# Expert gate and up products with the weights as the stationary operand, from a ring of copies; register loads spread out, one load of x issued later

### Which function is being tuned?

```python
x = x + cross_attention(layernorm(x), ctx)      # x: (2, 1024, 256), ctx: (2, 77, 256), 8 heads of 64
xt = layernorm(x).reshape(2048, 256)
gates = softmax(xt @ Wg.T)                      # 16 experts
scores, inds = top_k(gates, 2); scores /= scores.sum()
g = einsum('td,ehd->teh', xt, We_gate)          # hidden size 128 per expert
u = einsum('td,ehd->teh', xt, We_up)
y_all = einsum('teh,edh->ted', silu(g) * u, We_down)
y = sum over the two chosen experts of y_all * score
shared = (silu(xt @ Ws_gate.T) * (xt @ Ws_up.T)) @ Ws_down.T     # hidden size 512
x = x + y + sigmoid(xt @ Wsg.T) * shared
```

### What does the change do?

In the expert stage gate and up change sides: the weights (128x128 blocks) become the stationary operand and the 128 transposed rows the moving one, so that h comes out transposed. The transpose of h on TensorE (`turn_h`) and its copy by VectorE (`eht_out`) go. The weights of each tile are first copied by VectorE from `we_sb` at the register's offset into a ring of four (`w_in`, 128x512 each). VectorE now loads the offsets into registers: four of them between the shared slices 16 to 19, one before the last of them is finished off, the rest one per tile. Down moves ahead of the next gate and up in TensorE's order, and ScalarE's `y_out` ahead of its silu. At the start, the first load of x is issued once the query weights are in, `WARM` falls from 56 to 38 matmuls, and two orders are changed: `fold_o(0)` takes three slices before the first scores, and VectorE's statistics of tiles 4 to 7 come behind the second tile's maxima and shift. The PSUM banks of the first shared slices behind the expert stage are permuted to match.

```diff
@@ -17,6 +17,7 @@
 
 XS_RING = 10
 YS_RING = 4
+W_RING = 4
 LN_EPS = 1e-5
 
 RSQRT_MAGIC = 0x5F3759DF
@@ -81,7 +82,7 @@
     LOGITS_AT = (6, 10)
     TURNED_AT = (7, 11)
     RANKS_AT = T - 2
-    WARM = 56
+    WARM = 38
 
     with ExitStack() as ctx:
         def sb(name, shape, dt=F32):
@@ -228,11 +229,12 @@
 
         xs, ys = part(XS_RING, XW), part(YS_RING, D)
         xst = part(2, KD * P).rearrange("p n (k c) -> p n k c", k=KD)
-        esg, eh, eht = part(2, P), part(2, P), part(2, P)
+        esg, eh = part(2, P), part(2, P)
         first = rows0[:, :, 0:D]
         probs_flat = probs[0:1, :, :].rearrange("p a m -> p (a m)")
         past = probs_flat[:, 0:ET * E].rearrange("p (t e) -> p t e", e=E)
         steps = probs_flat[:, ET * E:ET * E + E * E].rearrange("p (a e) -> p a e", e=E)
+        w_in = rows0[:, :, :].rearrange("p t c -> p (t c)")[:, 0:W_RING * KD * 2 * P].rearrange("p (n c) -> p n c", n=W_RING)
         spare = sg[:, 0, 0:CONST_BLOCKS * (XW - D)].rearrange("p (n c) -> p n c", n=CONST_BLOCKS)
         wk_sb = attn_w[:, 0, :].rearrange("p (k n) -> p k n", k=KD)
         wv_sb = attn_w[:, 1, :].rearrange("p (k n) -> p k n", k=KD)
@@ -249,7 +251,7 @@
             lt_in_ps lt_set logits_in_ps lg_set picked_set before_set ranks_in_ps ranked gaps_set side_set weights_set
             pos_set tgate_set counted pads_known padded experts_set stamped bo_cleared
             ws_high_set ws_split x2t_low_set shared_in_ps silu_set hp_set hs_high_set hs_set down_in_ps shared_added
-            xst_in_ps xst_set gu_in_ps esg_set eh_set eht_in_ps eht_set y_in_ps ys_set kept
+            xst_in_ps xst_set w_in_set gu_in_ps esg_set eh_set y_in_ps ys_set kept
             first_added combined out_stored warm_set""".split()
         S = {n: sem(n) for n in names}
         x_in = [sem(f"x_in{c}") for c in range(T // G4)]
@@ -275,8 +277,8 @@
             m, last = n - NG_FIRST * SJ, (ET - 1) % 2
             if m < 0:
                 return quad[:, n % 4 // 2, n % 2, :]
-            return (turned[:, 1 - last, :], turned[:, last, :], quad[:, 0, 1 - last, :], quad[:, 0, last, :],
-                    quad[:, 1, last, :], quad[:, 1, 1 - last, :])[m % 6]
+            return (quad[:, 1, 0, :], quad[:, 1, 1, :], turned[:, 1 - last, :], turned[:, last, :],
+                    quad[:, 0, 1 - last, :], quad[:, 0, last, :])[m % 6]
 
         def out_bank(t):
 
@@ -616,12 +618,12 @@
             fold_q(1)
             pe.wait_ge(S["vt_set"], 2 * PAIRS)
             pe.wait_ge(S["wo_in"], 16)
-            fold_o(0, range(2))
+            fold_o(0, range(3))
             pe.wait_ge(S["ident_set"], 1)
             pe.wait_ge(S["g_set"], KD)
             scores(0)
             fold_q(2)
-            fold_o(0, range(2, KC))
+            fold_o(0, range(3, KC))
             fold_q(3)
             pe.wait_ge(S["g_set"], KD + 1)
             scores(1)
@@ -713,11 +715,11 @@
                     if 4 <= n and m < 0:
                         pe.wait_ge(S["hp_set"], n - 3)
                     if 0 <= m < 2:
-                        pe.wait_ge(S["xst_set"], last_tile + m)
+                        pe.wait_ge(S["hp_set"], NG_FIRST * SJ)
                     if 2 <= m < 4:
-                        pe.wait_ge(S["eh_set"], last_tile + m - 2)
+                        pe.wait_ge(S["xst_set"], last_tile + m - 2)
                     if 4 <= m < 6:
-                        pe.wait_ge(S["eht_set"], ET)
+                        pe.wait_ge(S["eh_set"], last_tile + m - 4)
                     if 6 <= m:
                         pe.wait_ge(S["hp_set"], n - 5)
                     for half in range(2):
@@ -780,22 +782,23 @@
                     last = transpose(turned[:, t % 2, k * P:(k + 1) * P], xs[:, t % XS_RING, k * P:(k + 1) * P], ident[:, :])
                 last.then_inc(S["xst_in_ps"], 1)
 
-            def expert_in(t, off):
+            def expert_in(t):
                 pe.wait_ge(S["xst_set"], t + 1)
-                for k in range(KD):
-                    last = mm(quad[:, 0, t % 2, 0:2 * P], xst[:, t % 2, k, :], we_flat[:, bass.ds(off + k * 2 * P, 2 * P)],
-                              start=(k == 0), stop=(k == KD - 1))
+                pe.wait_ge(S["w_in_set"], t + 1)
+                if t >= 2:
+                    pe.wait_ge(S["eh_set"], t - 1)
+                for part in range(2):
+                    for k in range(KD):
+                        c = (k * 2 + part) * P
+                        last = mm(quad[:, 0, t % 2, part * P:(part + 1) * P], w_in[:, t % W_RING, c:c + P], xst[:, t % 2, k, :],
+                                  start=(k == 0), stop=(k == KD - 1))
                 last.then_inc(S["gu_in_ps"], 1)
 
-            def turn_h(t):
+            def expert_out(t, off):
                 pe.wait_ge(S["eh_set"], t + 1)
-                transpose(quad[:, 1, t % 2, 0:P], eh[:, t % 2, :], ident[:, :]).then_inc(S["eht_in_ps"], 1)
-
-            def expert_out(t, off):
-                pe.wait_ge(S["eht_set"], t + 1)
                 if t >= 2:
                     pe.wait_ge(S["ys_set"], t - 1)
-                mm(result[:, t % 2, 0:D], eht[:, t % 2, :], we_flat[:, bass.ds(off + KD * 2 * P, D)],
+                mm(result[:, t % 2, 0:D], eh[:, t % 2, :], we_flat[:, bass.ds(off + KD * 2 * P, D)],
                    start=True, stop=True).then_inc(S["y_in_ps"], 1)
 
             pe.wait_ge(S["experts_set"], 2)
@@ -803,22 +806,21 @@
             offs = [weights_at(0), weights_at(1), weights_at(2)]
             turn_xs(0)
             turn_xs(1)
-            expert_in(0, offs[0])
+            expert_in(0)
             turn_xs(2)
-            expert_in(1, offs[1])
+            expert_in(1)
             pe.wait_ge(S["shared_added"], NG_FIRST * SG)
 
             for t in range(ET):
-                turn_h(t)
                 if t + 3 < ET:
                     turn_xs(t + 3)
-                if t + 2 < ET:
-                    expert_in(t + 2, offs[2])
-                if t + 3 < ET:
-                    offs.append(weights_at(t + 3))
                 if t >= ET - 2:
                     shared_in(NG_FIRST, (t - ET + 2,))
                 expert_out(t, offs.pop(0))
+                if t + 2 < ET:
+                    expert_in(t + 2)
+                if t + 3 < ET:
+                    offs.append(weights_at(t + 3))
 
             shared_in(NG_FIRST, (2, 3))
             pe.wait_ge(S["ys_set"], ET)
@@ -836,8 +838,8 @@
 
             act.wait_ge(S["warm_set"], 1)
             nc.scalar.activation(silu_seed[:, :], warm_sb[:, 0:1], ACT.Exp)
+            act.wait_ge(S["wq_in"], 16)
             act.dma_start(x_all[:, 0:G4, :], rows(x)[:, 0, 0:G4, :]).then_inc(x_in[0], 16)
-            act.wait_ge(S["wq_in"], 16)
             wq_spare = (probs[:, 0, 0:D], probs[:, 1, 0:D], hp[:, 0, 0:D], hp[:, 1, 0:D])
             for j in range(PAIRS):
                 nc.scalar.activation(wq_spare[j], wqt_sb[:, j, :], ACT.Copy, scale=-1.0 / D,
@@ -876,8 +878,8 @@
             g_out(0)
             g_out(1)
             vo_out(1)
+            vo_out(2)
             g_out(2)
-            vo_out(2)
             exps(0)
             vo_out(3)
             vo_out(4)
@@ -1023,9 +1025,9 @@
             for t in range(ET):
                 if t + 3 < ET:
                     xst_out(t + 3)
+                y_out(t)
                 if t + 2 < ET:
                     expert_silu(t + 2)
-                y_out(t)
                 if t == ET - 2:
                     shared_silu(NG_FIRST * SJ)
 
@@ -1133,10 +1135,10 @@
             g_rest(2)
             sums(0)
             invert(0)
-            norm1_var(G4, 2 * G4, norm1_stats(G4, 2 * G4))
             g_rest(3)
             maxima(1)
             shift(1)
+            norm1_var(G4, 2 * G4, norm1_stats(G4, 2 * G4))
             vo_bias(1)
             sums(1)
             invert(1)
@@ -1359,14 +1361,34 @@
             add_shared(4)
             add_shared(5)
 
+            def weights_at(t):
+                return dve.value_load(expert_off[0:1, t:t + 1], min_val=0, max_val=(E - 1) * EW)
+
+            def copy_w_in(t, off):
+                if t >= W_RING:
+                    dve.wait_ge(S["gu_in_ps"], t - W_RING + 1)
+                v.tensor_copy(w_in[:, t % W_RING, :], we_flat[:, bass.ds(off, KD * 2 * P)]).then_inc(S["w_in_set"], 1)
+
+            dve.wait_ge(S["experts_set"], 2)
+            offs = []
             for g in range(4, NG_FIRST):
                 for n in range(g * SJ, (g + 1) * SJ):
                     shared_h(n)
+                    offs.append(weights_at(n - 4 * SJ))
                 for t in range((g - 1) * SG, g * SG):
                     add_shared(t)
+            offs.append(weights_at(W_RING))
             hs_rest(NG_FIRST * SJ - 1)
-            for t in range((NG_FIRST - 1) * SG, NG_FIRST * SG):
-                add_shared(t)
+            dve.wait_ge(S["we_in"], 16 * WE_PARTS)
+            for g in range(TG):
+                for c in range(2):
```

(20 more changed lines are left out.)

### What did one profiled run look like?

The page is one execution under the profiler, slowest core; times in us unless marked ns, Lnnn a source line. Parts: engine busy times, 40 slices in busy tenths (PEclk is TensorE's granted clock), DMA queues, the critical chain, the costliest instruction groups (busy, mean ns, idle before and its releaser), DMA issues.

```text
span 265.7 us, 5693 instructions
## 1 busy us (share of the span) xinstructions
PE 252.2 (95%) x1681; PEld 229.1 (86%) x1681; DVE 158.6 (60%) x503; ACT 130.5 (49%) x343; POOL 143.1 (54%) x190
## 2 busy tenths in 40 slices
PE   8998999999999999789999989999999999999990
PEld 8887988997898987669999978888888888899990
DVE  0788488896766798348877523333333333345895
ACT  2634646565555645453323315666666666644320
POOL 8714389886564333877778604555555555540000
PEclk9999999999999999999999999999999999999997
DMA  6999990000000029993475535666665542226944
GB/s 236 353 375 382 335 168 3 2 0 0 0 2 0 1 66 351 320 342 122 124 212 187 199 94 142 184 188 200 190 189 164 165 135 80 81 78 220 398 175 158
DMA packets 29301, 43.99 MB, mean 166 GB/s; under 512 B 7084, under 2 KB 22137, under 8 KB 29017
## 3 DMA queue, kind: packets, MB, share of 16 engines
q1 hardware_dynamic: 23080, 26.25, 32.9%
q0 software_dynamic: 3792, 10.43, 10.7%
q10 hardware_dynamic: 2400, 6.97, 7.9%
HBM read 26.99 MB, written 18.77 MB: 172 GB/s over the span
## 4 chain that ended last, share of the span: by engine, by line
PE 82%; DVE 8%; DMA 3%; issue 2%; POOL 2%; ACT 1%; SPq 0%; DVEq 0%; POOLq 0%
PE quad L786 15%; PE quad L727 13%; PE result L593 12%; PE quad L572 8%; PE result L798 8%; PE result L741 7%; PE turned L780 4%; DMA attn_w<-in_wv 3%; PE turned L584 3%; PE turned L727 2%; PE quad L792 2%; DVE x_all L1404 1%; PE turned L560 1%; POOL tokens_by_expert L480 1%; PE quad L546 1%
## 5 line engine op out<-in xcount | busy, mean ns | idle before, releaser
L521 POOL DMA_INDIRECT results<-expert_bufs,keep x47 | 45.1, 960 | 41.4 <-ACT expert_bufs L1015 41.4
L786 PE MATMUL quad<-we_sb,expert_bufs 128*128 x188 | 48.5, 380 | 0.2 <-ACT expert_bufs L1002 0.2
L1379 DVE TENSOR_TENSOR expert_bufs<-expert_bufs,quad 128x128 f32<-128x128 f32 x47 | 13.5, 288 | 48.2 <-ACT expert_bufs L1008 48.2
L593 PE MATMUL result<-vo_sb,pt_sb 128*128 128x256 f32 (+1 forms) x160 | 37.7, 382 | 1.0 <-ACT pt_sb L896 0.8
L480 POOL DMA_INDIRECT tokens_by_expert<-rows,pos x32 | 32.1, 1004 | 10.5 <-issue 7.6
L786 PEld LDWEIGHTS quad<-we_sb,expert_bufs 128*128 128x128 f32 x188 | 32.0, 190 | 3.0 <-issue 0.4
L593 PEld LDWEIGHTS result<-vo_sb,pt_sb 128*128 128x128 f32 (+1 forms) x160 | 29.5, 190 | 5.8 <-ACT pt_sb L896 1.3
L727 PE MATMUL quad<-x2t_high,wsi_high 128*128 128x256 f32 x112 | 32.2, 287 | 0.0
L727 PE MATMUL quad<-x2t_high,wsi_low 128*128 128x256 f32 x112 | 31.6, 282 | 0.0
L727 PE MATMUL quad<-low,wsi_high 128*128 128x256 f32 x112 | 31.2, 279 | 0.0
L798 PE MATMUL result<-we_sb,expert_bufs 128*128 x94 | 28.0, 379 | 0.0
(11 more groups left out here) (204 smaller groups left out, 602.0 us busy)
## 6 DMA issues: line engine op xcount, KB each, us to landing
we_sb<-in_w_expert ACTq DMA_DIRECT2D x4, 1536.0 KB, 9.1
expert_bufs<-tokens_by_expert SPq DMA_DIRECT2D x47, 130.0 KB, 2.2
tokens_by_expert<-filler SPq DMA_DIRECT2D x1, 3968.0 KB, 22.2
tokens_by_expert<-tokens_by_expert SPq DMA_DIRECT2D x16, 130.0 KB
rows<-in_x_t SPq DMA_DIRECT2D x4, 512.0 KB, 12.0
rows<-results SPq DMA_DIRECT2D x4, 512.0 KB, 7.8
we_sb<-results SPq DMA_DIRECT2D x4, 512.0 KB, 8.5
x_all<-in_x SPq DMA_DIRECT2D x3, 512.0 KB, 13.4
```

What stands on the lines that cost most here:

```text
L521: pool.indirect_dma_start(results_dram, bass.IndirectOffsetOnAxis(keep[:, t, 0:1].bitcast(U32), 0), ys[:, t % YS_RING, :], None).then_inc( ...
L593: last = mm(result_x, pt_sb[0:KEYS[c], c, :], vo_sb[0:KEYS[c], t // TB, c, :], start=(c == 0), stop=(c == KC - 1))
L786: last = mm(quad[:, 0, t % 2, 0:2 * P], xst[:, t % 2, k, :], we_flat[:, bass.ds(off + k * 2 * P, 2 * P)], start=(k == 0), stop=(k == KD - 1))
L1379: v.tensor_tensor(eh[:, t % 2, :], esg[:, t % 2, :], quad[:, 0, t % 2, P:2 * P], ALU.mult).then_inc(S["eh_set"], 1)
```

### What were the times without the change?

| what | value |
|---|---|
| median of the runs | 268.33 us |
| the profiled execution, own time | 268.26 us |
| the profiled execution, span | 265.7 us |
| PE busy | 252.2 us (95%) |
| DVE, ACT, POOL busy | 158.6, 130.5, 143.1 us |
| PE's share of the chain that ended last | 82% |
| mean granted TensorE clock | 0.995 |

### What happened to the run time?

The kernel now needs 1.6% less time.

The kernel after takes 263.43 us (263.18 to 264.28) against 268.15 us, a ratio of 0.984 with a 95% interval of 0.982 to 0.986. Its profiled execution has a span of 261.3 us, 4.4 less than before. The mean granted TensorE clock was 0.993 (0.995 before).

The account below looks back on a forecast made before the run. The never-idle matmul engine was taken to set the expert stage's pace. Gains of 4 + 0.5 + 1 + 0.5 = 6 us off 268.3 led to 262.4 us, 8 times in 10 between 258 and 269.

Parts of the forecast that it names:

- The main step: Expert stage: matmul engine sets the pace; dropping the transpose of h cuts a tile from 1.62 to 1.53 us.
- Two terms for the front: First stage: moving VectorE's second statistics batch gains 1 us; loading x behind the query weights about 0.5 us.
- The forecast of 4 us for the tiles: Expert stage: 0.09 us less per tile, 4 us over 47 tiles.
- The further 0.5 us for the shorter path at the stage's start and end: Expert stage's start and end: the missing hop gives about 0.5 us.
- Eight passes for four: Expert stage gate/up: eight passes of 128 columns, about 0.110 us each, cost 0.88 us; four of 256 cost 0.86.
- The strongest way to slower: Expert stage: 190 ns loads hold passes at 0.131 us, tile 1.70 us, 271 us total; slower by over 1%: 0.11.
- the copy of the weights: Expert stage, VectorE: a 128x512 copy of 0.3 to 0.6 us fits into 1.0 us of waiting per tile.
- VectorE's second statistics batch ... moves behind it: Front: statistics of 1.28 + 0.39 + 0.17 us leave the chain before g_low; fold takes back half, gaining 1 us.
- the load of x: Front: with x behind the query weights, the value weights on the chain land earlier, about 0.5 us gained.

### Why was the prediction right, and where a step missed?

The forecast was 262.4 us, range 258 to 269, faster by over 1% at 0.75; 263.43 us was measured, 1.6% faster. The main step held. Two terms for the front were wrong in opposite ways, so that the total came nearer than its parts: that is luck.

**The main cause: a transpose less in TensorE's stream.** In the expert stage TensorE is never idle, and a tile took 1.62 us before and 1.54 after. The stage fell from 75.28 to 71.51 us, 3.8 of the span's 4.4 us. With the expert part alone, the first stage left as before, the kernel took 263.84 us, so nearly all of the gain is there. With one unused transpose put back in 45 of the 47 tiles, a tile took 1.65 us and the stage 76.4 us, 4.9 more: what was saved is the 0.11 us of TensorE's time in the transpose of h, not the wait for the hop through VectorE. The forecast of 4 us for the tiles was right by 0.2. The further 0.5 us for the shorter path at the stage's start and end was hardly there: the tiles' 0.082 us over 46 tiles already give the 3.8.

**Eight passes for four.** The forecast took 0.88 us for the eight gate/up passes of 128 columns, from the columns between 154 and 256; they took 0.89 for 0.87 before. The strongest way to slower was that a weight load, 190 ns long in the profile, could not be fed fast enough, so that a pass took 0.131 us. It did not come, but it was nearer than the forecast said: with only 64 of the 128 columns multiplied and all loads kept, eight passes still took 0.84 us, 0.105 each. So a pass with a new load has a floor, most likely the load itself, just under the 0.111 us that it takes with 128 columns, and the swap costs just 0.03 us per tile. "TensorE: Matmul & The Clock Gate" of the Trainium skill, in its section on LDWEIGHTS, gives P / 1.2 ns for a load of P columns. By that formula an estimate for 128 columns is 107 ns, and the 105 ns of this run are close to it.

**The copy is hidden.** The forecast gave the copy of the weights 0.3 to 0.6 us in an engine with 1.0 us of waiting per tile. It took 0.53 us, and VectorE still waits 0.6 us per tile.

**The step that failed: "VectorE's second statistics batch ... moves behind it", about 1 us gained.** Moving it cost time, about 0.8 us. With the statistics alone back in the old place the kernel took 261.99 us, 1.4 less than the kernel after. In the traced executions 0.5 us of that is not due to the move: the query weights took 4.94 us to load for 5.42. In another run with the first stage of the kernel after, where they took 5.03 us, the scores of the third tile started at 27.02 us for 26.25 with the old order. The chain showed the batch ahead of g_low, and the forecast took what stands there as gain when it leaves. But the work went into the same queue, behind the maxima and the shift of the second tile and ahead of the bias addition, which TensorE's fold needs in its middle. There TensorE waited 1.7 us; with the old order it waits 1.1 us, for g_low.

**A term that was too small: the load of x.** 0.5 us was forecast for x behind the query weights. With x loaded first again and 56 warm matmuls the kernel took 264.33 us, so the pair is worth 0.9 us by the times, and 1.2 to 1.6 us by the start of the third tile's scores (28.66 us for 27.41, or for 27.02 where the query weights landed sooner). The step itself held: the value weights landed 6.3 us after their issue for 8.1, and they left the chain. x and the warm matmuls were not tried apart, but with x first the chain goes through the load of the value weights and not through the warm matmuls. With the statistics in their old place as well, the third tile's scores started 2.0 us earlier than with the whole first stage as before (26.25 for 28.27). The new order of `fold_o` was not tried alone; 2.0 less 1.6 leaves at most some 0.4 us for it. So the front could give about 2 us, and the move of the statistics gave some 0.8 us of it back.

**A cost that was not priced: a register load in front of a subtraction.** The forecast had no term for VectorE's register loads ahead of the stage. One stands between an addition and the subtraction that TensorE waits for. With it moved behind that subtraction, TensorE's next products started 0.32 us earlier (152.48 for 152.80) and the kernel took 262.75 us; its span was 0.3 us shorter.

In the sum, 6 us were forecast and 4.7 came by the medians, 4.4 by the spans of the two traces: 3.8 for 4.5 in the expert stage, and 0.9 for 1.5 at the front, less 0.35 just ahead of the expert stage, nearly all for the register load.

### What carries over to other kernels?

Where TensorE is never idle, swapping the stationary and the moving side is worth it when the product then comes out in the layout that the next product needs: the transpose saved is the gain, and the price is the extra weight loads. Here they cost almost nothing with 128 moving columns per fp32 pass, 0.111 us, and with 64 the pass still took 0.105 us, so halving the columns would have gained nothing. Work that stands on the chain is no gain by leaving its place; follow it to its new place in the same engine's queue and ask who waits behind it there. A register load put in front of an instruction that another engine waits for is part of that wait, here 0.3 us. Before a difference of half a microsecond is put down to an edit, look in the traces whether the loads at the start landed at the same time.

### What did the runs show of the hardware?

- An fp32 pass with a new load of 128 weight columns took 0.105 us with 64 moving columns, 0.111 with 128, 0.131 with 154 and 0.216 with 256. The profile lists each of those loads at about 190 ns, though the passes come as little as 105 ns apart, so that duration is not the rate of loads.
- The same 128x512 fp32 copy on VectorE took 0.42 us ahead of the stage, where GpSimd was idle, and 0.53 us within it (minimum 418, median 531 ns), where GpSimd issued an indirect DMA for each tile; those stayed at 960 ns in both kernels. "SBUF — State Buffer" of the Trainium skill, in its section on the two sides of SBUF, says that such a copy and GpSimd exclude each other for a whole instruction. The trace shows a milder case: one copy ran from 196.71 to 197.24 us across a GpSimd issue of 196.05 to 197.01, though GpSimd's times in a profile are rough. With half the gate/up columns a copy overlapped such an issue for 0.36 us, for 0.30, and the median copy took 0.58 us. That the overlap is the cause of the added time was not tried.
- The time that a load takes can differ between executions of the same code. The query weights' load at the start took 5.42, 5.03, 5.51 and 5.45 us in four traced kernels with the same first stage. The first load of the results at the end landed after 8.2 us with the transpose put back, where VectorE waited 3.2 us for it and the stretch behind the expert stage took 35.2 us for 32.95; the cause of that one is open.
